# The first layer of a two-pass expert network: weights as moving data, with a turn of its result, instead of copied weights as stationary data

## The edit

The first weights are no longer copied. They are the moving data of two products of 512 columns, with the turned rows xsT as stationary data, into pM1 (another PSUM tensor, free in this stage). ScalarE copies the result, rows by hidden channels, to hs; TensorE turns it in four 128 x 128 pieces into pT2 (hidden_turned); bias and ReLU are as before. TensorE now reads the expert's number for this product too, and ScalarE no longer reads it for the copy. The order of both engines is changed accordingly.

```diff
--- before.py
+++ after.py
@@ -1032,11 +1032,11 @@
         rest = tile([NR - 2, 2 * D]); out1 = tile([3, 2 * D])
         first = part(late, 8 * L, [2, 2 * D])
         row = lambda n: first[:, n % NR, :] if n % NR < 2 else rest[:, n % NR - 2, :]
-        xsT = tile([2, KD * P]); ws = tile([2, KD * HE]); hT = tile([2, HE])
+        xsT = tile([2, KD * P]); hs = tile([2, HE]); hT = tile([2, HE])
         st = sb("st_e", [P, 2, GROUP, 6]); mv = sb("mv_e", [P, 2, GROUP, 2]); rs = sb("rs_e", [P, 4, GROUP]); spare = sb("spare_e", [P, 1])
 
         Q = [ctx.enter_context(nc.psum_tensor(f"m_Q{i}", [P, 2, CH], F32)) for i in range(4)]
-        pT1, _, pM2, pT2 = Q
+        pT1, pM1, pM2, pT2 = Q
         dA, du, _, Y = (q[:, :, :].rearrange("p a b -> p (a b)") for q in Q)
         X = [Q[2][:, i, :] for i in range(2)]
         R0, R1 = Q[3][:, 0, :], Q[3][:, 1, :]
@@ -1055,7 +1055,7 @@
         pads = sem("e_pads"); sc = sem("e_scattered"); ext_in = sem("e_ext_in");
         e_in = sem("e_small_in"); w1_in = sem("e_w1_in"); w2_in = sem("e_w2_in"); b2_in = sem("e_b2_in")
         r_in = [sem(f"e_row_in{i}") for i in range(NR)]; mx_in = [sem(f"e_mx_in{i}") for i in range(NX)]
-        t1 = sem("e_t1"); t1c = sem("e_t1c"); picked = sem("e_picked")
+        t1 = sem("e_t1"); t1c = sem("e_t1c"); m1 = sem("e_m1"); m1c = sem("e_m1c")
         t2 = sem("e_t2"); t2c = sem("e_t2c"); m2 = sem("e_m2"); m2c = sem("e_m2c")
         row_ok = sem("e_row_ok"); r1_out = [sem(f"e_r1_out{i}") for i in range(3)]
         ln = sem("e_ln"); fn = sem("e_fn"); sl = sem("e_silu"); fin = sem("e_fin"); og_out = [sem(f"e_og_out{i}") for i in range(NF)]; f_out = sem("e_out")
@@ -1539,19 +1539,17 @@
                     q = r * NTILE + n
                     ac.wait_ge(t1, q + 1)
                     if q >= 2:
-                        ac.wait_ge(t2, q - 1)
+                        ac.wait_ge(m1, q - 1)
                     A(xsT[:, q % 2, :], pT1[:, q % 2, 0:KD * P], ACT.Identity).then_inc(t1c, 1)
 
-                def pick(r, n):
+                def hidden(r, n):
                     q = r * NTILE + n
-                    if q == 0:
-                        ac.wait_ge(w1_in, 16 * E)
+                    ac.wait_ge(m1, q + 1)
                     if q >= 2:
                         ac.wait_ge(t2, q - 1)
-                    e = ac.value_load(texp[0:1, r, n:n + 1], min_val=0, max_val=E - 1)
-                    A(ws[:, q % 2, :].rearrange("p (k n) -> p k n", k=KD), e_w1[:, :, bass.ds(e * HE, HE)], ACT.Identity).then_inc(picked, 1)
-
-                def hidden(r, n):
+                    A(hs[:, q % 2, :], pM1[:, q % 2, :], ACT.Identity).then_inc(m1c, 1)
+
+                def hidden_turned(r, n):
                     q = r * NTILE + n
                     ac.wait_ge(t2, q + 1)
                     if q >= 2:
@@ -1567,14 +1565,15 @@
                     A(f[:, n % NF, :], f[:, n % NF, :], ACT.Silu).then_inc(sl, 1)
 
                 for r in range(2):
-                    for n in range(2):
-                        pick(r, n)
-                        turned_in(r, n)
+                    turned_in(r, 0)
+                    hidden(r, 0)
+                    turned_in(r, 1)
                     for n in range(NTILE):
-                        hidden(r, n)
+                        hidden_turned(r, n)
+                        if n + 1 < NTILE:
+                            hidden(r, n + 1)
                         if n + 2 < NTILE:
                             turned_in(r, n + 2)
-                            pick(r, n + 2)
                         if r:
                             for i in FINISH[n]:
                                 silu(i + 1)
@@ -1891,14 +1890,23 @@
 
                 def hidden(r, n):
                     q = r * NTILE + n
+                    e = pe.value_load(texp[0:1, r, n:n + 1], min_val=0, max_val=E - 1)
+                    if q == 0:
+                        pe.wait_ge(w1_in, 16 * E)
                     pe.wait_ge(t1c, q + 1)
-                    pe.wait_ge(picked, q + 1)
+                    if q >= 2:
+                        pe.wait_ge(m1c, q - 1)
+                    for k in range(KD):
+                        ins = mm(pM1[:, q % 2, :], xsT[:, q % 2, k * P:(k + 1) * P], e_w1[:, k, bass.ds(e * HE, HE)], start=(k == 0), stop=(k == KD - 1))
+                    ins.then_inc(m1, 1)
+
+                def hidden_turned(r, n):
+                    q = r * NTILE + n
+                    pe.wait_ge(m1c, q + 1)
                     if q >= 2:
                         pe.wait_ge(t2c, q - 1)
-                    for m in range(HE // P):
-                        for k in range(KD):
-                            ins = mm(pT2[:, q % 2, m * P:(m + 1) * P], ws[:, q % 2, k * HE + m * P:k * HE + (m + 1) * P],
-                                     xsT[:, q % 2, k * P:(k + 1) * P], start=(k == 0), stop=(k == KD - 1))
+                    for k in range(HE // P):
+                        ins = nc.tensor.transpose(pT2[:, q % 2, k * P:(k + 1) * P], hs[:, q % 2, k * P:(k + 1) * P], ident[:, :])
                     ins.then_inc(t2, 1)
 
                 def rows_out(r, n):
@@ -1917,9 +1925,11 @@
                 for r in range(2):
                     if r:
                         turned_in(r, 0)
+                    hidden(r, 0)
+                    if r:
                         turned_in(r, 1)
-                    hidden(r, 0)
                     for n in range(NTILE):
+                        hidden_turned(r, n)
                         if n + 1 < NTILE:
                             hidden(r, n + 1)
                         if n + 2 < NTILE:
```

## The computation

```python
h = jax.nn.relu(jnp.einsum('bld,edh->eblh', x, W1) + b1[:, None, None, :])
return jnp.einsum('eblh,ehd->ebld', h, W2) + b2[:, None, None, :]
...
for i in range(TOP_K):                       # TOP_K = 2
    eo = _selected_expert(boost, topk_idx[:, :, i], W1, b1, W2, b2)
    outs.append(eo)
    if i < TOP_K - 1:
        boost = boost + ALPHA * jax.lax.stop_gradient(eo)
fused = sum((topk_vals[:, :, i:i + 1] * outs[i] for i in range(TOP_K)))
return _layer_norm(residual + fused, ln_gamma, ln_beta)
```

## Where the time went without the edit

| what | value |
|---|---|
| median time | 2308.77 us (2307.21 to 2311.29, 3 runs) |
| profiled execution, its time and its span | 2311.29 us, 2309.6 us |
| scan ends, first expert product | 1930.2 us, 1936.3 us |
| pass 0, output products (L1913) from start to start | 4.08 us (1941.01 to 2087.85, 36 tiles) |
| pass 1, groups of three tiles from start to start | 13.96 us (L1745 at 2181.28 and 2195.24) |
| 2000 to 2050 us: busy PE, PEld, DVE, ACT, POOL | 48.78, 42.45, 15.61, 30.50, 11.37 us |
| 2150 to 2200 us: the same | 43.69, 37.86, 44.03, 32.61, 31.59 us |
| granted TensorE clock in these two stretches | 1.00, 1.00 |

### Profiler output for the unedited kernel

How to read it: one execution, slowest core, us unless ns; L and a number is a source line. 1 busy time by engine, 2 the same in 40 slices (tenths; PEclk the granted TensorE clock), 3 DMA queues, 4 the chain that set the end, 5 groups by cost and what they waited for, 6 DMA issues and landing times. The chain is left out here.

```text
span 2309.6 us, 25591 instructions
## 1 busy us (share of the span) xinstructions
PE 1934.5 (84%) x7956; PEld 1054.0 (46%) x7956; DVE 1716.8 (74%) x2363; ACT 1258.1 (54%) x1646; POOL 1225.2 (53%) x651
## 2 busy tenths in 40 slices
PE   5699879977997899889988998899876678998984
PEld 3335534643464345333324333433332235887873
DVE  4984498369826952699999999999989995333887
ACT  3873486258526741566654666466644334664663
POOL 2601351054106210278879899989986774223664
PEclk9899989999998999999998999999999999999997
DMA  6510641073007311688888988998899993223442
GB/s 163 138 37 0 156 108 29 0 198 76 19 19 182 74 37 47 69 313 282 287 287 295 308 289 262 317 318 283 266 289 377 331 327 132 98 97 106 138 136 79
DMA packets 182695, 402.63 MB, mean 174 GB/s; under 512 B 49454, under 2 KB 78384, under 8 KB 181410
## 3 DMA queue, kind: packets, MB, share of 16 engines
q1 hardware_dynamic: 170530, 371.10, 52.2%
q0 software_dynamic: 12032, 29.90, 4.5%
HBM read 356.30 MB, written 45.51 MB: 174 GB/s over the span
## 5 line engine op out<-in xcount | busy, mean ns | idle before, releaser
L1191 POOL TENSOR_TENSOR late<-late,rows 128x1024 f32<-128x1024 f32 x256 | 603.2, 2365 | 146.7 <-DVE late L1668 135.3
L1841 PE MATMUL m_Q<-late,ident_m 128*128 128x512 f32 x1024 | 526.6, 646 | 153.1 <-POOL late L1191 113.8
L1668 DVE TENSOR_TENSOR_SCAN late<-m_Q,late 128x1024 f32<-128x1024 f32 x256 | 586.3, 2290 | 45.1 <-ACT m_Q L1377 16.6
L1377 ACT ACTIVATE m_Q<-late,acol 128x1024 f32<-128x1024 f32 x256 | 286.1, 1118 | 362.8 <-DVE late L1668 360.6
L1841 PEld LDWEIGHTS m_Q<-late,ident_m 128*128 128x128 f32 x1024 | 194.3, 202 | 452.5 <-POOL late L1191 260.5
L1661 DVE TENSOR_TENSOR late<-m_Q,rows 128x1024 f32<-128x1024 f32 x256 | 307.2, 1200 | 12.8 <-DMA rows<-bc_s 12.6
L290 POOL TENSOR_TENSOR qkh<-early,qkh 128x1024 bf16<-128x1024 f32 x16 | 33.9, 2130 | 287.4 <-ACT qkh L561 287.4
L456 DVE SCALAR_TENSOR_TENSOR early<-early,work 128x1024 f32<-128x1024 f32 x128 | 155.9, 1218 | 25.2 <-ACT early L598 22.7
L1900 PE MATMUL m_Q<-late 128*128 128x128 f32 x1248 | 159.0, 282 | 8.0 <-DVE m_so L1696 0.8
L1900 PEld LDWEIGHTS m_Q<-late 128*128 128x128 f32 x1248 | 148.5, 194 | 32.7 <-issue 31.0
L606 ACT ACTIVATE early<-early 128x1024 f32<-128x1024 f32 x128 | 134.8, 1053 | 47.4 <-DVE early L461 46.1
(11 more groups left out here) (231 smaller groups left out, 3375.1 us busy)
## 6 DMA issues: line engine op xcount, KB each, us to landing
rows<-bc_s SPq DMA_DIRECT2D x512, 512.0 KB, 5.7
rows<-st_s SPq DMA_DIRECT2D x64, 384.0 KB, 5.7
st_s<-qkh SPq DMA_DIRECT2D x128, 96.0 KB, 2.4
r_s<-late SPq DMA_DIRECT2D x39, 256.0 KB, 2.0
rows<-st_s SPq DMA_DIRECT2D x32, 256.0 KB, 6.5
xin<-in_x SPq DMA_DIRECT2D x4, 1024.0 KB, 10.2
xres<-in_x SPq DMA_DIRECT2D x4, 1024.0 KB, 7.2
mx_s<-s SPq DMA_DIRECT2D x4, 1024.0 KB, 4.5
```

The lines of the kernel that those rows point to most:

```text
L1191: nc.gpsimd.tensor_tensor(pr[:, n % NH, :], h[:, n % NH, :], cb[:, n % NCB, :], ALU.mult).then_inc(pr_ok, 1)
L1377: A(dA[:, :], dt[:, (b * KI + m) % 2, :], ACT.Exp, scale=acol[:, m, i % NS:i % NS + 1]).then_inc(dA_ok, 1)
L1668: v_.tensor_tensor_scan(h[:, n % NH, :], dA[:, :], dB[:, n % 2, :], 0.0, ALU.mult, ALU.add).then_inc(h_ok, 1)
L1841: ins = mm(half(Y, c), ident[:, :], half(pr[:, n % NH, :], c), start=False, stop=(n % NS == NS - 1), skip_group_check=True)
```

## Measured

New time over old: 1.0078, so slower.

The changed kernel took 2328.49 us (median of 6 runs, 2323.8 to 2332.34) against 2310.49 us for the kernel before (6 runs, 2307.21 to 2316.15): a ratio of 1.0078, 95% interval 1.0059 to 1.0096. It is slower by about 18 us, with an interval of 14 to 22 us. The profiled execution took 2326.66 us, its span was 2324.9 us.

A forecast was written before the change was run, and what follows sets the result against it. It took TensorE and ScalarE together to bound pass 0, VectorE pass 1. TensorE's stream of 4.08 us gains nothing; 4 us for the tighter loop and 0.5 us at each pass's start give +5 us: 2313 us, between 2307 and 2320.

The forecast's parts named there:

- a loop through ScalarE: Pass 0: transposes, expert-number read, ReLU and release before the output product; 0.1 us a tile allowed, 39 x 0.1 = 4 us.
- The kernel before is bound by the ScalarE weight copy: Pass 0, kernel before: the weight copy's end releases the first-layer product, costing 0.28 us a tile.
- TensorE's stream after the change is 4.08 us: Pass 0, each tile: 1.71 + 0.44 + 0.22 + 1.71 = 4.08 us, against a period of 4.08; nothing gained.
- From the first transpose through read and ReLU to the output product it takes 2.4 us: Pass 0: 0.6 + 0.6 + 1.13 + 0.1 = 2.4 us, where TensorE's stream reaches the output product at 2.37.
- Half a microsecond at the start of each pass: Start of each pass: the intermediate copy, at most 2 x 0.38 us, is exposed; 0.5 us each.
- Nothing more in pass 1, where VectorE sets the pace: Second pass: TensorE has 13.96 us for three tiles and would need 12.6; no change expected.
- the stretch that the forecast read: Second pass: 170 us of the profile in which VectorE waits once, 1.6 us, for the output product.
- Faster, about 2303 us: Two of four transposes hide behind neighbouring products, 0.2 us a tile over 39 tiles, less the starts; faster: chance 0.06.
- A period of 4.3 us and 2318 us: Expert read costs more than the gap shows: period 4.3 us, 2318 us; no chance of its own given.
- The range: Whole kernel: 2313 us, between 2307 and 2320; chances 0.06 faster, 0.46 the same, 0.48 slower.

## Looking back

### Why the prediction was wrong

The forecast was 5 us slower, at most 2320 us; the kernel became about 18 us slower (2328.49 against 2310.49 us, ratio 1.0078, interval 1.0059 to 1.0096). The direction was right, and so was the place where it looked for the loss, a loop through ScalarE; the size of that loop was not.

**The main cause.** After the change the tiles of pass 0 follow each other in 4.38 us instead of 4.07, and the period is a closed loop over two engines: output product, 1.83 us; four transposes, ScalarE's read of the expert number, ReLU, release of the next output product, 2.56 us. ScalarE reads the number only after the transposes are done, so the read's 0.54 us lies in the loop. Three runs show it, each with one edit to the changed kernel. With the read moved ahead of the wait and nothing else touched, the period fell to 4.10 us and the time to 2316.64 us, 1.0021 of the kernel before. With the read left in its place and the output product released by quarters of the ReLU, it fell to 4.10 us as well (2319.53 us, 1.0040). With the number read twice it rose to 4.93 us (2374.27 us, one run). Taking away TensorE's own new read, so that it always takes one fixed expert's first weights, changed nothing: 4.38 us, 1.0069. The granted clock can't be it: it was 1.00 through pass 0 before and after.

The chain of waits shows why the place of the read counts: the read begins 0.02 us after the last transpose. By the Trainium skill (Perfetto Trace Analysis, "Per-engine timelines"), an instruction that only the sequencer executes waits for its semaphores in the sequencer itself, which fetches the next one only afterwards, while an activation waits in a queue behind it. The trace agrees: with its wait ahead of it, the read was not hidden, though ScalarE's arithmetic stood idle for 2.43 us before each ReLU, the read included. Of the read's length the Trainium skill (DMA: Bandwidth & Descriptors, "Latency and other measured facts") gives a floor of about 600 ns for a tensor_load; the rows here show 0.28 us for the load and 0.54 us for all that the read adds, and the measurement decides.

**Step by step.**

- *The kernel before is bound by the ScalarE weight copy, 0.28 us a tile over TensorE's own stream of 3.79 us.* Right, and somewhat small. With ScalarE's read of the expert number moved ahead of its wait for the turned rows, so that the copy starts 0.35 us earlier, the kernel before took 2298.98 us, 0.9943, at a period of 3.73 us: TensorE's own stream is 3.73, and the copy cost 0.34.
- *TensorE's stream after the change is 4.08 us.* Right: 4.10 us once the loop no longer binds. The first layer's product takes 1.71 us instead of 1.78 (the 1.86 us of the forecast are what it took while the copy held it up), but the four transposes add 0.44. The change therefore made TensorE's own work longer by 0.37 us a tile (4.10 against 3.73); against 4.07 that hardly shows, because the kernel before was held up by ScalarE by nearly as much.
- *From the first transpose through read and ReLU to the output product it takes 2.4 us, where TensorE's other work lets it start at 2.37, so 0.1 us a tile.* This is the step that failed. Its terms, 0.6 + 0.6 for transposes and read, 1.13 for the ReLU and 0.1 for the release, are 2.43; they measured 1.28, 1.14 and 0.14, together 2.56 us, which is 0.19 more than 2.37, on a path with no slack. And a term was missing: an output product that has to wait takes 1.83 us instead of 1.73. With the 0.02 by which the stream itself is longer that makes 0.31 us a tile, three times what was allowed: 11.6 us in pass 0 instead of 4. For the missing term the Trainium skill (Perfetto Trace Analysis, "Tensor Engine Instruction (MATMUL, LD_WEIGHTS)") says that TensorE's queue can pull a weight load ahead of running matmuls. The trace agrees where the data are ready (with the early read the load starts 0.11 us ahead of its matmul) and shows the limit: this load reads the ReLU's result, starts only after it, and the product's third record starts 0.53 us after its first instead of 0.43. The kernel before has the same 0.53 at its last output product of pass 0, which waits for the ReLU too (2093.65 to 2094.18). That the late load takes these 0.10 us is a reading of the rows; no run separates it from the restart of an idle engine.
- *The last tile.* Left out of the sum. In the kernel before, the last two output products of pass 0 stand 2.11 us apart, since no first-layer product lies between them. The loop is not shortened by that: 4.38 us, 2.3 us lost.
- *Half a microsecond at the start of each pass.* 0.9 us in pass 0 (5.6 us from first product to first output product, against 4.7) and 1.0 in pass 1 (7.36 against 6.32). In pass 0 TensorE stands idle for 0.69 us ahead of the first four transposes, until the intermediate copy is done. In pass 1 the start runs in part at a granted clock of 0.50, before (2108 to 2110 us) and after (2118 to 2120 us), and is longer for it in both; in the changed kernel the first product takes 3.57 us instead of 1.71.
- *Nothing more in pass 1, where VectorE sets the pace.* Right for the steady part: three tiles took 13.94 us as before, and the loop needs 3 x 4.38 = 13.1. But ahead of it VectorE waits for TensorE for some tiles, in the kernel before 9.76, 1.63 and 1.63 us, of which the stretch that the forecast read holds only the last; pass 1 took 2.7 us more in all. With the number read twice in the changed kernel the loop needs 14.8 us for three tiles, and then pass 1 too went by it (219.9 us instead of 206.5).
- *The two other outcomes it named.* Faster, about 2303 us, if two transposes hid behind their neighbours: they did not, four take 0.44 us of the stream. A period of 4.3 us and 2318 us, if the read cost more than its 0.6 us: the period came out past that, 4.38, but transposes and read together were only 0.08 us over (1.28 against 1.2).
- *The range.* Its upper end, 2320 us, left 7 us for a loop with no slack at all, when every 0.1 us of it was worth 4 us in pass 0.

**What stays open.** The stages ahead of the experts differ by up to 10.7 us between profiled executions (1934.9 to 1945.6 us) with their code unchanged; no run here asks why.

### What to carry to other kernels

When a change puts another engine between two pieces of TensorE's work, add up the closed loop, from the sequencers' rows as well, and set it against the stream it must hide behind; if the two are within a few tenths of a microsecond, the loop can win, as it did here (2.56 us against 2.37); and add what a product that has to wait takes longer (0.10 us here) and the last iteration, which the loop does not shorten. A register read whose address is known early belongs ahead of the wait, not behind it: moving that one line was worth 12 to 13 us in either version of this kernel. And find out what bounds the kernel before: the copy that the change removed cost far less than its 1.06 us, and starting it earlier made the kernel 0.6% faster, while removing it made it 0.8% slower.

### What the runs showed of the hardware

A read of a number from on-chip memory into a register of ScalarE adds 0.54 us to what waits for it: a load of 0.28 us, a register operation of 0.15 us and a check, each with its gap (in the kernel before, the loads ahead of the ReLU were longer, 0.38 us in the median); two in a row add it twice (1.28 to 1.82 us from first transpose to ReLU). The same read on TensorE, ahead of the first-layer product, cost nothing that shows: without it the period stayed at 4.38 us. A float32 128 x 128 transpose takes one record and 0.11 us of TensorE's stream; a product of the same size takes two records, and eight of them 1.78 us. A product that had to wait for its stationary data took 1.83 us, one that had not 1.73. After the pause between the passes the granted clock was 0.50 for about 10 us, and two products of 512 columns took 3.57 us instead of 1.71.
